# A one-core language-model layer: the order of SyncE's transfers and the steps of small work in the attention stage

### What does this kernel compute?

```python
h = take(table, tokens) + bias
q, k, v = split(layernorm(h) @ w_qkv.T + b_qkv)
attn = softmax(q @ k.T * 16 ** -0.5)
h = h + (attn @ v) @ w_out.T + b_out
p = sigmoid(layernorm(h) @ gate_w.T)
top_vals, sel = top_k(p, 2)
weights = top_vals / (top_vals.sum(-1) + 1e-6)
ranks = cumsum(onehot(sel))[sel] - 1          # place in the expert's queue
padded[slot] = x                              # slot = sel * capacity + rank
out = gelu(padded @ w1) @ w2
h = h + (out[slot] * weights).sum(over the 2 experts)
```

### What was edited?

On SyncE's queue the transfers of a query/key stack go from 8 steps behind the start of their query/key piece to 10, and within one step they stand behind the transfers of maxima, heads and inverses. The sums of exponentials are sent ahead of the heads. The fourth query/key piece starts at step 92 (98 before), the ranks at 100 (96), the first scatters at 106 (102) and the second at 120 (110), the copy of base into h2 at 80 (92) and the new base at 82 (95). With that the fourth stack goes at step 102 (106 before).

```diff
--- before.py
+++ after.py
@@ -46,12 +46,12 @@
 S1_ROWS = (1, 0)
 
 
-QK_AT = (0, 32, 64, 98)
+QK_AT = (0, 32, 64, 92)
 OUT_AT = (8, 10, 12, 14, 18, 20, 26, 28)
 V_AT = ((22, 30, 42, 44), (74, 76, 78, 80))
 X_AT = (46, 48, 50, 54)
 X2_AT = (58, 60, 62, 72)
-GATE_AT, RANK_AT = (82, 84), 96
+GATE_AT, RANK_AT = (82, 84), 100
 MAX_AT = 24
 
 GATHER_AT = (2, 3, 5, 6, 7, 9, 10, 11)
@@ -59,12 +59,14 @@
 STAT1_AT = (22, 23, 32, 33, 34, 35, 36, 37, 38)
 LN1_AT, LN2_AT = 40, 48
 LN1_ROWS_AT, LN2_ROWS_AT = (40, 41, 42, 43, 44, 45, 46, 47), (48, 49, 50, 51, 52, 53, 57, 58)
-HOLD_AT, BASE_AT = 92, 95
+HOLD_AT, BASE_AT = 80, 82
 
 
 O_AT = (18, 2)
+
+SEND_STACK_AFTER = 10
 HEADS_AFTER, INVERT_AFTER, KEEP_AFTER, SPREAD_AFTER, DIVIDE_AFTER = 1, 4, 5, 7, 12
-SEND_AT = (102, 110)
+SEND_AT = (106, 120)
 
 
 def table_of_small_work():
@@ -333,7 +335,34 @@
                                 sp.dma_start(dram["spare"], empty[:, :, 0:C]).then_inc(zeroed, 16)
                             if at % 5 in (1, 3) and at // 5 * 2 + at % 5 // 2 < BLOCKS:
                                 sp.dma_start(dram["slots_t"][at // 5 * 2 + at % 5 // 2], empty[:, :, :]).then_inc(zeroed, 16)
-                        if t == QK_AT[g] + 8 and here(flags, g + 2):
+                        if o == MAX_AT + 1 and here(flags, g + 1):
+                            wait(sp, max_rows_s, w * G + g + 2)
+                            for r in range(PAIR):
+                                sp.dma_start(q_stack[(g + 1) % G][HALF * r + KQ:HALF * r + KS, :].bitcast(F32),
+                                             max_rows[32 * r:32 * r + 32, :]).then_inc(max_in[(g + 1) % G], 16)
+                        for lu, nh in halves_of_heads(t, HEADS_AFTER):
+                            if here(flags, lu):
+
+                                i = (w * G + lu) * 2 + nh
+                                wait(sp, oT_s, i + 1)
+                                wait(sp, wide_in, 16 * i)
+                                wait(sp, on_s, w * G + lu // 2 * 2 - 1 + nh)
+                                wait(sp, heads_in, 16 * HG * i)
+                                sp.dma_start(sums[:, :], oT[HD:P:32, nh, :]).then_inc(sums_in, 16)
+                                for h in range(HG):
+                                    at = 64 * (lu % 2) + HD * h
+                                    sp.dma_start(heads[at:at + HD, nh, :], oT[32 * h:32 * h + HD, nh, :]).then_inc(heads_in, 16)
+                        for lu, nh in halves_of_heads(t, KEEP_AFTER):
+                            if here(flags, lu):
+                                wait(sp, inverse_s, (w * G + lu) * 2 + nh + 1)
+                                sp.dma_start(dram["inverse"].rearrange("(p n) -> p n", n=32), inverse[:, :]).then_inc(inverse_out, 16)
+                        for lu, nh in halves_of_heads(t, SPREAD_AFTER):
+                            if here(flags, lu):
+                                wait(sp, inverse_out, 16 * ((w * G + lu) * 2 + nh + 1))
+                                at = 64 * (lu % 2)
+                                sp.dma_start(inverse_wide[at:at + 64, nh, :],
+                                             dram["inverse"].rearrange("(h n) -> h n", h=HG).unsqueeze(1).broadcast_to((HG, HD, 512))).then_inc(wide_in, 16)
+                        if t == QK_AT[g] + SEND_STACK_AFTER and here(flags, g + 2):
                             u, gb, b = w * G + g + 2, (g + 2) % G, w + (g + 2) // G
                             if u < G:
                                 sp.wait_ge(ones_s, PAIR * (u + 1))
@@ -347,33 +376,6 @@
                                     if w >= 0:
                                         sp.dma_start(k_stack[gb][rows, :].bitcast(F32),
                                                      qk_part[K_TERMS[n]][HALF + frm:HALF + frm + 32, :].bitcast(F32)).then_inc(stack_in[gb], 16)
-                        if o == MAX_AT + 1 and here(flags, g + 1):
-                            wait(sp, max_rows_s, w * G + g + 2)
-                            for r in range(PAIR):
-                                sp.dma_start(q_stack[(g + 1) % G][HALF * r + KQ:HALF * r + KS, :].bitcast(F32),
-                                             max_rows[32 * r:32 * r + 32, :]).then_inc(max_in[(g + 1) % G], 16)
-                        for lu, nh in halves_of_heads(t, HEADS_AFTER):
-                            if here(flags, lu):
-
-                                i = (w * G + lu) * 2 + nh
-                                wait(sp, oT_s, i + 1)
-                                wait(sp, wide_in, 16 * i)
-                                wait(sp, on_s, w * G + lu // 2 * 2 - 1 + nh)
-                                wait(sp, heads_in, 16 * HG * i)
-                                for h in range(HG):
-                                    at = 64 * (lu % 2) + HD * h
-                                    sp.dma_start(heads[at:at + HD, nh, :], oT[32 * h:32 * h + HD, nh, :]).then_inc(heads_in, 16)
-                                sp.dma_start(sums[:, :], oT[HD:P:32, nh, :]).then_inc(sums_in, 16)
-                        for lu, nh in halves_of_heads(t, KEEP_AFTER):
-                            if here(flags, lu):
-                                wait(sp, inverse_s, (w * G + lu) * 2 + nh + 1)
-                                sp.dma_start(dram["inverse"].rearrange("(p n) -> p n", n=32), inverse[:, :]).then_inc(inverse_out, 16)
-                        for lu, nh in halves_of_heads(t, SPREAD_AFTER):
-                            if here(flags, lu):
-                                wait(sp, inverse_out, 16 * ((w * G + lu) * 2 + nh + 1))
-                                at = 64 * (lu % 2)
-                                sp.dma_start(inverse_wide[at:at + 64, nh, :],
-                                             dram["inverse"].rearrange("(h n) -> h n", h=HG).unsqueeze(1).broadcast_to((HG, HD, 512))).then_inc(wide_in, 16)
                         if t == OUT_AT[-1] + 2 and prv:
                             wait(sp, h2_s, w * NT)
                             sp.dma_start(dram["out"][w - 1], h2[:, :, :]).then_inc(h2_st, 16)
```

### What did one profiled run look like?

One profiled execution on the slowest core, in us unless ns is written; L12 is line 12 of the kernel. 1 busy time (PEld: TensorE's weight loads), 2 busy tenths in 40 slices (PEclk: granted clock), 3 DMA queues, 4 the chain that ended last, 5 costly groups with the idle time before them and its releaser, 6 DMA issues. The chain is left out here.

```text
span 4609.9 us, 75673 instructions
## 1 busy us (share of the span) xinstructions
PE 4311.5 (94%) x27820; PEld 2174.0 (47%) x27820; DVE 3410.0 (74%) x6498; ACT 2958.1 (64%) x5554; POOL 1704.1 (37%) x1412
## 2 busy tenths in 40 slices
PE   6999999999999999999999999999998699999998
PEld 3333333333333333333333333333333599999997
DVE  6877888888888888888788888888884355555453
ACT  0777776767686777777676768777776244444443
POOL 2223333333333333333333334334212355555555
PEclk6999999999999999999899999999998799999999
DMA  3676333232333232333323232323220355565554
GB/s 74 159 173 164 73 50 66 49 66 40 57 52 59 40 58 42 57 54 54 49 48 51 46 58 44 65 42 57 40 48 23 83 107 96 106 107 106 106 107 67
DMA packets 268033, 327.55 MB, mean 71 GB/s; under 512 B 64528, under 2 KB 216848, under 8 KB 267664
## 3 DMA queue, kind: packets, MB, share of 16 engines
q1 hardware_dynamic: 202576, 256.98, 28.5%
q0 software_dynamic: 64512, 64.16, 10.1%
q10 hardware_dynamic: 576, 1.57, 0.3%
HBM read 94.01 MB, written 136.38 MB: 50 GB/s over the span
## 5 line engine op out<-in xcount | busy, mean ns | idle before, releaser
L707 DVE TENSOR_REDUCE half_max<-s_ps 128x1 f32<-128x512 f32 x4096 | 2599.9, 683 | 512.3 <-PE s_ps L857 499.1
L590 ACT ACTIVATE probs<-s_ps 128x512 f32<-128x512 f32 x4096 | 2213.3, 598 | 799.5 <-PE s_ps L864 779.8
L857 PE MATMUL s_ps<-k_stack,q_stack 48*128 48x512 f32 x4096 | 1616.3, 475 | 77.3 <-DVE half_max L707 57.7
L864 PE MATMUL s_ps<-q_stack,k_stack 50*128 50x512 f32 x4096 | 1597.8, 469 | 24.8 <-DMA k_stack<-qk_part 23.4
L864 PEld LDWEIGHTS s_ps<-q_stack,k_stack 50*128 50x128 f32 x4096 | 662.7, 193 | 1240.4 <-ACT probs L590 907.0
L890 PE MATMUL o_ps<-probs,v_sb 128*32 128x512 f32 (+1 forms) x10168 | 1217.1, 553 | 0.4 <-ACT probs L590 0.4
L857 PEld LDWEIGHTS s_ps<-k_stack,q_stack 48*128 48x128 f32 x4096 | 652.5, 195 | 164.0 <-DVE half_max L707 142.5
L997 POOL DMA_INDIRECT out_rows<-y,token_of x320 | 523.5, 1636 | 471.1 <-DVE y L1077 209.8
L439 POOL TENSOR_TENSOR qk_part<-qk_full,qk_part 128x512 fp32r<-128x512 f32 x128 | 163.7, 1279 | 1197.3 <-ACT qk_part L529 1197.3
L1042 ACT ACTIVATE hid_full<-hid_ps 128x512 f32<-128x512 f32 x320 | 191.3, 598 | 543.4 <-PE hid_ps L1117 543.4
L1129 PE MATMUL y_ps<-w,hid 128*128 128x256 f32 x3840 | 479.4, 284 | 0.0
(11 more groups left out here) (127 smaller groups left out, 2651.3 us busy)
## 6 DMA issues: line engine op xcount, KB each, us to landing
q_stack<-qk_part SPq DMA_DIRECT2D x384, 128.0 KB, 5.7
k_stack<-qk_part SPq DMA_DIRECT2D x372, 128.0 KB, 6.1
slot_rows<-empty SPq DMA_DIRECT2D x80, 516.0 KB, 6.6
rows<-slot_rows SPq DMA_DIRECT2D x80, 516.0 KB, 4.4
heads<-oT SPq DMA_DIRECT2D x512, 32.0 KB
inverse_wide<-inverse_sums SPq DMA_DIRECT2D x128, 128.0 KB
out_rows<-h SPq DMA_DIRECT2D x16, 1024.0 KB, 4.4
w_raw<-in_w SPq DMA_DIRECT2D x32, 512.0 KB, 6.0
```

What stands on the lines that cost most here:

```text
L590: act.activation(probs[(t // 2) % 2][:, 2 * hp + i, :], s2_ps[:, ((w * WIN + t) * 2 + i) % RING, :], ACT.Exp, scale=HD ** -0.5).then_inc(e ...
L707: dve.tensor_reduce(half_max[u % 2][:, at, step % 2:step % 2 + 1], s1_ps[:, (u * SC + step * 2 + i) % RING, :], AX.X, ALU.max).then_inc(s1 ...
L857: pe.matmul(s1_ps[:, block % RING, :], q_stack[gb][at:at + KQ, pair * N + n * P:pair * N + n * P + P], k_stack[gb][at:at + KQ, cols:cols + ...
L864: pe.matmul(s2_ps[:, block % RING, :], k_stack[g][at:at + KS, hp * N + mt * P:hp * N + mt * P + P], q_stack[g][at:at + KS, cols:cols + 512 ...
```

### What were the times without the change?

| | before |
|---|---|
| time, median of 3 | 4626.84 us (4623.49 to 4634.07) |
| profiled execution | 4611.67 us, its span 4609.9 us |
| TensorE matmul busy | 4311.5 us, 94% |
| TensorE weight load busy | 2174.0 us, 47% |
| VectorE busy | 3410.0 us, 74% |
| ScalarE busy | 2958.1 us, 64% |
| GpSimd busy | 1704.1 us, 37% |
| mean granted TensorE clock | 0.94 |

### What happened to the run time?

Change in run time: -4.5%.

| | before | after |
|---|---|---|
| time, median of 4 | 4630.45 us (4623.49 to 4636.61) | 4408.42 us (4401.15 to 4420.09) |
| span of the profiled execution | 4609.9 us | 4399.4 us |
| mean granted TensorE clock | 0.94 | 0.968 |

The medians lie 222 us apart, a ratio of 0.952. The ratio of the comparison is 0.9546, with a 95% interval of 0.9511 to 0.9581; of 4630 us that is 210 us, and the spans of the two profiled executions lie 210.5 us apart. So the gain is some 210 to 222 us, 13 to 14 us for each of 16 windows. The prediction had 4514 us and the range 4475 to 4575.

A forecast was written before the change was run, and what follows sets the result against it. The prediction took TensorE to set the pace in the attention windows. 125 us for stops plus about 48 us for the clock, less about 60 us, gave net 113 us: 4514 us, range 4475 to 4575.

The forecast's parts named there:

- The stops: TensorE's three waits in each attention window (row maxima, multiplied heads, stack) go: 7.8 us a window, 125 us in 16.
- The clock: Behind two of TensorE's stops, 3 to 4 us run at 1.2 GHz and lose half; about 16 x 3 = 48 us gained.
- The deduction: About 60 us taken off for stops returning as waits for VectorE and ScalarE, and for the moved GpSimd work.
- The earlier inverses: On SyncE's queue, the inverses' spread goes ahead of twelve stack transfers, sums ahead of heads: 9 to 12 us earlier.
- The way to slower: Stack lands after TensorE reaches step 22 of each group: 2 us in 64 groups, 128 us, about 4642 us; slower 0.04.

### Why the prediction had the right stops and half of the gain

**The main cause.** The change takes away three stops of TensorE in nearly every one of 16 windows (for the parts of the row maxima, for the heads multiplied by their inverses, and for a query/key stack) and, with them, most of the time at the low clock. A window went from 215.2 to 201.2 us, by 14.0 us: TensorE's idle time fell from 10.6 to 3.0 us (7.6 us), and the work that it lost at 1.2 GHz from 10.9 to 2.8 us (8.0 us), less 1.7 us for time that the rest takes more. These are means over 13 windows, which hold 182 us of the 210.5 us between the spans of the two profiled executions; the rest lies in the other three windows, not all of which had the three stops, and at the ends. The medians of the timed runs lie 222 us apart, and their ratio, 0.9546, says 210 us.

**The stops: right.** The prediction read 7.8 us of waits a window off the trace and expected all three to go. They went: 45.9, 40.4 and 22.6 us in 14 windows became 0, 0 and 0.5 us, and 7.6 us of idle time a window went with them. The causes that it named were a second set of scatters ahead of the row maxima on GpSimd, twelve stack transfers ahead of the spread of the inverses on SyncE's queue, and a query/key piece that came too late. They hold singly. With the second set of scatters alone put behind the row maxima, only the wait for the maxima went, ratio 0.984. With the stack's transfers alone put behind those of the inverses, only the wait for the multiplied heads went, ratio 0.988. With the fourth query/key piece alone put back in the changed kernel, only the wait for the stack came back in every window (24.4 us in 14), and the ratio was 0.973 instead of 0.955 (0.981 for this part). The three multiply to 0.954, so no more than about a per cent, the uncertainty of the product, can be left over.

**The clock: the term that was mis-sized.** The prediction put the work lost at the low clock at 3 us a window, from 3 to 4 us at 1.2 GHz behind each of two stops, read in a single window, and took the clock to be full elsewhere. Over 13 windows the low clock held for 23.4 us a window and the change took that to 5.8 us; the lost work fell by 8.0 us a window, 128 us in 16 where 48 us were forecast. Three things made it larger:

- In that window the 8 us stretch around the stop for the maxima ended while the clock was still low: in stretches of 2 us the low time is 6.8 us, and not 3.8. Over 13 windows, the low time around the stops for the stack and the maxima was 8.9 us a window, that around the stop for the multiplied heads 4.2 us, and both went to nothing: 5.8 us of lost work.
- The short stop for the stack has low time behind it too, though the clock had stood at 1.00 there in the window looked at. Where it stands alone, in the kernel before with only the second set of scatters put behind the maxima and in the changed kernel with the fourth piece put back, it has 4.2 us a window, with 2.1 us of lost work, and none in about half of the windows.
- A third place was overlooked. While VectorE chooses the experts (the gate's work), TensorE stops for moments and the clock can fall for long: from 1556 to 1569 us it stood at 1.2 GHz while TensorE was busy in nearly all of it. Here the kernel before has 10.2 us of low time a window and the kernel after 5.8, 2.3 us of lost work less, though TensorE is idle there as long as before (1.5 and 1.7 us). In the window that the prediction looked at, the clock did not fall here.

That the idleness of the two long stops brings the low clock, and that the low clock costs time, was shown by filling: with 3.7 us of useless matmuls ahead of each of the two, and the waits themselves as they were, the kernel before got 42 us faster (ratio 0.991, 0.987 to 0.995). Its low time fell from 23.4 to 13.1 us a window, and behind the stop for the multiplied heads from 4.2 us to nothing. The Trainium skill says the same of the direction, on the page "TensorE: Matmul & The Clock Gate", Part 1: the throttled state is the default and activity releases it. This trace agrees, with a granted clock of 0.60 and 0.55 from 1228 to 1232 us, behind the empty end of the stop for the multiplied heads, and 1.00 at that place in all 13 windows once the stop was filled.

A microsecond counted as lost lengthens the kernel by somewhat less than one. On one chip, timed runs of the kernel before went from 4567 us at a mean clock of 0.953 to 4625 us at 0.938: by (1 - clock) times the time that is 72 us of lost work more, for 58 us of time, a share of 0.8, and runs in between say 0.7. Single windows of the kernel before with only the second set of scatters moved say 0.74 (204.7 us with 1.7 us lost, 218.2 us with 20.0). By these shares the 8.0 us are worth about 6 us a window, an estimate from these numbers.

**The deduction: wrong in size.** The prediction took off about 60 us for stops that would come back as waits for VectorE and ScalarE, and for GpSimd's moved work. TensorE's wait for VectorE went only from 37.9 to 42.2 us in 14 windows, and the rest of a window, neither idle nor lost, grew by 1.7 us, 27 us in all. That is about the part of the lost work that cost no time. In the windows after, VectorE is busy 179 of 201 us. With GpSimd's two copies and the sums put back, the changed kernel took the same time.

With the clock term and the deduction as measured, the sum would have been 125 + 128 us less 27 us, 226 us, a little over the measured 210 to 222 because not all of the 16 windows have all three stops.

**The earlier inverses: nearly right, with one part idle.** The spread of the inverses was to come 9 to 12 us earlier, by the new order and by sending the sums ahead of the heads. The multiply moved 8.4 us ahead in relation to the next parts of the maxima (11.1 to 19.5 us) in one half of the heads and some 10 us in the other, enough for TensorE's longest wait of 3.7 us. The twelve transfers had held the spread back by 8.3 us of issuing alone (1208.60 to 1216.93 us). The sums have no share in what was gained: with them behind the heads again, and the two copies on GpSimd back at their old steps, the changed kernel took 4410.5 us, ratio 0.9548 against 0.9546. In the kernel before the inverses were sent to DRAM at 1206.19 us and the twelve began at 1208.60 us; in the kernel after the spread follows that sending by 1.7 us. So the inverses had very likely landed when the twelve began, and an earlier sum could not have moved the spread.

**The way to slower did not come.** The stack was to land too late for TensorE at step 22 of a group. Its transfers started 0.70 us behind the inverse's spread (1201.08 and 1201.78 us), and their landing time rose only from 5.7 and 6.1 us to 6.8 and 7.3 us (medians from the page). TensorE waited for a stack once, 0.5 us.

**What stays open.** Why the low stretch lasts from 3 to 20 us at one place in one window and another is not settled. Nor is why the low time at the gate is shorter after the change: both kernels with the fourth piece six steps earlier have less of it (5.8 and 5.2 us a window) than the five without (6.8 to 10.2), but the ranks moved with the piece, and only one execution of each was read. The kernel after still has 5.8 us a window of it, all at the gate; taking that away was not tried. With the order on SyncE's queue alone, the profiled execution won its idle time and, in sum, nothing on the clock, though its median was 57 us faster: the low time behind the stop that went was gone, and that around the two stops that stayed was longer.

### What carries over to other kernels?

When TensorE is the engine that sets the pace, list its stops by what ends them, look for the piece in program order that holds the releaser back (here a scatter set ahead of a small copy on GpSimd, and twelve transfers ahead of one on SyncE's queue), and move that piece. Price a stop by its length plus the work lost at the low clock, and take this from the clock of many windows in fine stretches, not from one: here the lost work was as large as the idle time (8.0 and 7.6 us a window). Count it by place too, so that low time far from any stop is not put down to one.

### What did the runs show of the hardware that was not expected?

Short stops matter for the clock. A stop of 1.6 us a window had 4.2 us a window at 1.2 GHz behind it, in about half of the windows. The low clock also held while TensorE was busy throughout: in the kernel before, 8.00 us of busy time, with 48 matmul records, in the 8 us from 1560 to 1568 us at a clock of 0.50. Two stretches of the kernel after:

```profile
1272.00:1280.00 8.00, 6.76 (x43) 2.12 (x43) 7.62 (x29) 4.62 (x9) 0.58 (x2) 0.82 0.03 6
1280.00:1288.00 8.00, 8.00 (x46) 2.61 (x46) 6.75 (x23) 4.34 (x8) 0.00 (x0) 0.75 0.05 17
```

They are the only place in that window where the clock falls, behind moments of idle time that sum to 1.24 us, in 8 us in which VectorE works for 7.62 us. The times of one and the same kernel follow this clock: on one chip, timed runs of the kernel before took 4567 us at a mean clock of 0.953, 4597 at 0.944, 4605 at 0.943 and 4625 at 0.938.
